# Adjacency-masked attention with a residual norm: two of twelve value blocks as split fp32r products

**Profile.** One profiled execution on the slowest core, in us unless ns is written; L12 is line 12 of the kernel. 1 busy time (PEld: TensorE's weight loads), 2 busy tenths in 40 slices (PEclk: granted clock), 3 DMA queues, 4 the chain that ended last, 5 costly groups with the idle time before them and its releaser, 6 DMA issues.

```text
span 949.2 us, 12481 instructions
## 1 busy us (share of the span) xinstructions
PE 920.5 (97%) x4104; PEld 771.9 (81%) x4104; DVE 744.4 (78%) x910; ACT 752.5 (79%) x786; POOL 684.9 (72%) x878
## 2 busy tenths in 40 slices
PE   7869999999999999999999999999999999999986
PEld 4558888888888888888888888888888888888875
DVE  4867788878877888788788778887887788878874
ACT  4786797797977977978879779779797797797872
POOL 0575867876878678768777786787687867876775
PEclk9989999999999999999999999999999999999999
DMA  9995776877778768768777787687777777876632
GB/s 364 320 258 184 241 259 207 270 223 255 224 250 255 236 209 277 237 229 247 236 255 234 231 256 257 210 269 220 259 223 249 253 237 213 272 238 224 216 78 53
DMA packets 91536, 223.76 MB, mean 236 GB/s; under 512 B 13584, under 2 KB 65616, under 8 KB 91472
## 3 DMA queue, kind: packets, MB, share of 16 engines
q1 hardware_dynamic: 90448, 219.83, 72.1%
q0 software_dynamic: 1024, 3.15, 1.4%
HBM read 163.64 MB, written 3.15 MB: 176 GB/s over the span
## 4 chain that ended last, share of the span: by engine, by line
PE 94%; DMA 2%; DVE 1%; issue 1%; SPq 1%; ACT 0%; POOLq 0%; DVEq 0%; POOL 0%
PE sum_ps L297 51%; PE score_ps L278 14%; PE score_ps L276 14%; PE score_ps L277 14%; DMA cols_of<-ring 2%; PE sum_ps L258 1%; PE sum_ps L304 1%; DVE ring L389 1%; SPq L207 1%; DVE ring L404 1%; DMA ring<-inputs_t_dram 0%; ACT ring L349 0%; ACT cols_of L358 0%; DVE exp_bias L399 0%; POOLq L75 0%
## 5 line engine op out<-in xcount | busy, mean ns | idle before, releaser
L525 POOL COPY cols_of<-ring 32x768 f32<-32x768 f32 x758 | 625.4, 825 | 217.3 <-DVE ring L404 186.0
L297 PE MATMUL sum_ps<-cols_of,values_sb 128*128 128x256 f32 x2304 | 587.1, 379 | 10.6 <-DMA cols_of<-ring 5.8
L297 PEld LDWEIGHTS sum_ps<-cols_of,values_sb 128*128 128x128 f32 x2304 | 435.3, 189 | 92.0 <-issue 6.3
L349 ACT ACTIVATE ring<-ring,exp_bias 128x1536 f32<-128x1536 f32 x192 | 301.7, 1572 | 154.1 <-DVE exp_bias L399 151.7
L404 DVE STREAM_TRANSPOSE ring<-ring 128x1536 f32<-128x1536 f32 x192 | 339.7, 1769 | 83.0 <-ACT ring L349 82.8
L389 DVE CUSTOM_DVE_ANT_0 ring<-score_ps,ring 128x1536 f32<-128x1536 f32 x192 | 333.4, 1736 | 46.1 <-PE score_ps L278 46.0
L276 PE MATMUL score_ps<-keys_hi,query_hi 128*128 128x512 f32 x576 | 328.7, 571 | 6.1 <-DVE unit_max L389 6.1
L342 ACT ACTIVATE ring<-ring 128x1536 f32<-128x1536 int32 x192 | 282.4, 1472 | 6.3 <-DMA ring<-adj_dram 6.3
L278 PE MATMUL score_ps<-keys_hi,query_lo 128*128 128x512 f32 x576 | 228.1, 396 | 0.0
L277 PE MATMUL score_ps<-keys_lo,query_hi 128*128 128x512 f32 x576 | 226.4, 393 | 0.0
L358 ACT ACTIVATE cols_of<-ring 32x768 f32<-32x768 f32 x197 | 165.9, 842 | 6.5 <-DVE ring L404 3.1
(11 more groups left out here) (24 smaller groups left out, 123.1 us busy)
## 6 DMA issues: line engine op xcount, KB each, us to landing
ring<-adj_dram SPq DMA_DIRECT2D x178, 768.0 KB, 5.8
cols_of<-ring SPq DMA_DIRECT2D x571, 96.0 KB, 2.2
ring<-adj_dram SPq DMA_DIRECT2D x7, 1536.0 KB, 18.2
ring<-inputs_t_dram SPq DMA_DIRECT2D x4, 768.0 KB, 11.4
xt_sb<-x_t_dram SPq DMA_DIRECT2D x24, 128.0 KB, 5.9
values_sb<-values_dram POOLq DMA_DIRECT2D x16, 192.0 KB, 16.2
x_sb<-x_dram SPq DMA_DIRECT2D x24, 128.0 KB, 6.1
out_dram<-out_sb SPq DMA_DIRECT2D x24, 128.0 KB, 6.1
```

What stands on the lines that cost most here:

```text
L297: last = pe.matmul(sum_ps[p % 2][:, 0, :], values_sb[:, k % CHUNKS, b, :], probs, start=q == 0 and b == 0, stop=q == STEPS - 1 and b == BL ...
L349: nc.scalar.activation(unit(g), unit(g), ACT.Exp, bias=exp_bias[:, p % 3, t : t + 1], scale=SCALE, accum_out=unit_sum[:, p % 3, t, c : c + ...
L525: last = nc.gpsimd.tensor_copy(turned(k, a, c), quadrant(k, a, c))
```

**Timings so far.**

- median of 3 runs: 951.3 us (950.98 to 951.74)
- profiled execution: 951.05 us, span 949.2 us
- TensorE (PE) busy: 920.5 us, 97%
- VectorE (DVE) busy: 744.4 us, 78%
- ScalarE (ACT) busy: 752.5 us, 79%
- GpSimd (POOL) busy: 684.9 us, 72%
- mean granted TensorE clock: 0.992

**Computes.**

```python
anchor_adj = jnp.einsum('md,de,ne->mn', xx_anchor, weight, input)   # xx_anchor is x
scores = jnp.where(adj > 0, anchor_adj, NEG_PAD)
atten = jax.nn.softmax(scores / TEMPERATURE, axis=1)
x = _layernorm(x + atten @ input, axis=-1)
```

**Modification.** The last two of the twelve blocks of a chunk, b = 10 and 11, are computed as three fp32r products of high and low parts. ScalarE copies their probabilities (128x512) to probs_hi, of which there is one, VectorE writes the rest back over them in place (probs_lo is cols_of itself under another type). The values' parts are made once, in the first four chunks. To find the memory, query_lo takes the place of xt_sb, the weight lies in cols_of, the output rows in x_sb, and summed_t has one buffer for two; loads and waits move with that.

```diff
+    SPLIT = 2
+    PLAIN = BLOCKS - SPLIT
...
-        values_sb = sb("values_sb", [P, CHUNKS, BLOCKS, P], F32)
+        values_sb, values_lo = twice("values", [P, CHUNKS, BLOCKS, P])
+
+        values_hi = sb("values_hi", [P, CHUNKS, SPLIT, P], F32R)
+        probs_hi = sb("probs_hi", [P, 8, SPLIT * Q], F32R)
...
-        cols_of = sb("cols_of", [P, TURNED, 2, 4, PART], F32)
+        cols_of, cols_lo = twice("cols_of", [P, TURNED, 2, 4, PART])
...
+        def split_columns(cols, k):
+            return cols[:, k % TURNED, :, :, PLAIN * Q :].rearrange("p t a m -> p (t a) m")
...
             def sum_values(s):
...
+                    if b < PLAIN:
+                        probs = cols_of[:, k % TURNED, :, :, b * Q : (b + 1) * Q].rearrange("p t a m -> p (t a) m")
+                        last = pe.matmul(to, values_sb[:, k % CHUNKS, b, :], probs, start=first, stop=end)
+                        continue
+                    if b == PLAIN:
+                        pe.wait_ge(probs_ready, k + 1)
+                        if k < CHUNKS:
+                            pe.wait_ge(values_ready, k + 1)
...
+                    pe.matmul(to, v_hi, p_hi, start=first, stop=False)
+                    pe.matmul(to, v_hi, p_lo, start=False, stop=False)
+                    last = pe.matmul(to, v_lo, p_hi, start=False, stop=end)
                 last.then_inc(steps_summed, 1)
...
+            def probs_high(k):
+                if by_dma(k):
+                    act.wait_ge(moved[k % TURNED], moves_landed(k))
+                act.wait_ge(pool_moved, k + 1)
+                act.wait_ge(act_moved, k + 1)
+                if k in HELPED:
+                    act.wait_ge(dve_moved, HELPED.index(k) + 1)
+                if k:
+                    act.wait_ge(steps_summed, CHUNK_STEPS * k)
+                nc.scalar.activation(probs_hi[:, :, :], split_columns(cols_of, k), ACT.Copy).then_inc(probs_hi_ready, 1)
...
             for g in range(ALL_UNITS):
                 exp(g)
+                if g % 2 and g >= 3:
+                    if g // 2 <= CHUNKS:
+                        values_high(g // 2 - 1)
+                    probs_high(g // 2 - 1)
                 if g + UNITS < ALL_UNITS:
                     mask(g + UNITS)
                 if g % 2 == 0 and g:
                     move(g // 2 - 1)
...
+            def probs_low(k):
+                dve.wait_ge(probs_hi_ready, k + 1)
+                nc.vector.tensor_tensor(split_columns(cols_lo, k), split_columns(cols_of, k),
+                                        probs_hi[:, :, :].bitcast(F32), ALU.subtract).then_inc(probs_ready, 1)
...
                     mask_scores(g + UNITS)
                     if g % UNITS == UNITS - 1:
                         bias(g // UNITS + 1)
+                if g % 2 == 0 and g >= 4:
+                    if g // 2 - 2 < CHUNKS:
+                        values_low(g // 2 - 2)
+                    probs_low(g // 2 - 2)
...
+            probs_low(ALL_CHUNKS - 2)
             norm(PAIRS - 2)
+            probs_low(ALL_CHUNKS - 1)
```

More of the change, by code:

```diff
@@ L78, in sb, with twice @@
             return ctx.enter_context(nc.sbuf_tensor(name, shape, dt))
+        def twice(name, shape):
+            at = nc.sbuf_base
+            plain = sb(name, shape, F32)
+            return plain, nc.alloc_sbuf_tensor_at(f"{name}_r", shape, F32R, offset=at)
         def psum(name, shape):
@@ L87, in gnn_attention_norm @@
         keys_lo = sb("keys_lo", [P, cols], F32R)
-        values_sb = sb("values_sb", [P, CHUNKS, BLOCKS, P], F32)
+        values_sb, values_lo = twice("values", [P, CHUNKS, BLOCKS, P])
+        values_hi = sb("values_hi", [P, CHUNKS, SPLIT, P], F32R)
+        probs_hi = sb("probs_hi", [P, 8, SPLIT * Q], F32R)
         ring = sb("ring", [P, SLOTS, 2, CHUNK], I32)
-        cols_of = sb("cols_of", [P, TURNED, 2, 4, PART], F32)
+        cols_of, cols_lo = twice("cols_of", [P, TURNED, 2, 4, PART])
         query_hi = sb("query_hi", [P, 2, 2 * P], F32R)
-        query_lo = sb("query_lo", [P, 2, 2 * P], F32R)
-        weight_sb = sb("weight_sb", [P, P], F32)
+        xt_sb, query_lo = twice("query_lo", [P, 2, 2 * P])
         identity = sb("identity", [P, P], F32)
-        xt_sb = sb("xt_sb", [P, 2, 2 * P], F32)
         x_sb = sb("x_sb", [P, 2, 2, P], F32)
-        out_sb = sb("out_sb", [P, 2, 2, P], F32)
-        summed_t = sb("summed_t", [P, 2, 2 * P], F32)
+        summed_t = sb("summed_t", [P, 2 * P], F32)
         unit_max = sb("unit_max", [P, 3, 2, CHUNKS], F32)
@@ L114, in gnn_attention_norm @@
         sum_ps = [psum(f"sum_ps{i}", [P, 2, 2 * P]) for i in range(2)]
+        weight_sb = cols_of[:, TURNED - 1, 0, 0, :P]
         inputs = ring[:, SLOTS - 2 :, :, :].bitcast(F32).rearrange("p s a n -> p (s a n)")
@@ L146, in gnn_attention_norm @@
         turned_back = sem("turned_back")
+        values_hi_ready = sem("values_hi_ready")
+        values_ready = sem("values_ready")
+        probs_hi_ready = sem("probs_hi_ready")
+        probs_ready = sem("probs_ready")
         denom_ready = sem("denom_ready")
@@ L181, in load_xt @@
             def load_xt(p):
-                sp.dma_start(xt_sb[:, p % 2, :],
-                             x_t[:, p * 2 * P : (p + 1) * 2 * P]).then_inc(xt_landed[p % 2], 16)
+                if p >= 2:
+                    sp.wait_ge(scores_made, UNITS * (p - 1))
+                sp.dma_start(xt_sb[:, p % 2, :], x_t[:, p * 2 * P : (p + 1) * 2 * P]).then_inc(xt_landed[p % 2], 16)
             def load_x(p):
+                if p >= 2:
+                    sp.wait_ge(out_stored[p % 2], 16 * (p // 2))
                 sp.dma_start(x_sb[:, p % 2, :, :], rows_of(x, p)).then_inc(x_landed[p % 2], 16)
@@ L210, in store @@
                 sp.wait_ge(normed, p + 1)
-                sp.dma_start(rows_of(out, p), out_sb[:, p % 2, :, :]).then_inc(out_stored[p % 2], 16)
-            sp.dma_start(weight_sb[:, :], weight_t).then_inc(weight_landed, 16)
+                sp.dma_start(rows_of(out, p), x_sb[:, p % 2, :, :]).then_inc(out_stored[p % 2], 16)
+            sp.dma_start(weight_sb, weight_t).then_inc(weight_landed, 16)
             load_inputs(0)
@@ L230, in _ @@
             load_x(1)
-            sp.wait_ge(query_ready, 1)
-            load_xt(2)
             for k in range(ALL_CHUNKS):
@@ L239, in _ @@
                     store(p - 2)
+                if c == 0 and p + 2 < PAIRS:
+                    load_xt(p + 2)
                 if c == 1 and p >= 2:
-                    sp.wait_ge(y_ready, p - 1)
                     load_x(p)
-                if c == CHUNKS - 1 and p + 3 < PAIRS:
-                    sp.wait_ge(query_ready, p + 2)
-                    load_xt(p + 3)
             store(PAIRS - 2)
@@ L257, in make_keys @@
                     pe.wait_ge(keys_ready, h - 1)
-                pe.matmul(sum_ps[h % 2][:, :, :].rearrange("p a n -> p (a n)"), weight_sb[:, :],
+                pe.matmul(sum_ps[h % 2][:, :, :].rearrange("p a n -> p (a n)"), weight_sb,
                           inputs[:, h * GROUP : (h + 1) * GROUP],
@@ L295, in sum_values @@
                 for b in (2 * j, 2 * j + 1):
-                    probs = cols_of[:, k % TURNED, :, :, b * Q : (b + 1) * Q].rearrange("p t a m -> p (t a) m")
-                    last = pe.matmul(sum_ps[p % 2][:, 0, :], values_sb[:, k % CHUNKS, b, :], probs,
-                                     start=q == 0 and b == 0, stop=q == STEPS - 1 and b == BLOCKS - 1)
+                    to = sum_ps[p % 2][:, 0, :]
+                    first, end = q == 0 and b == 0, q == STEPS - 1 and b == BLOCKS - 1
+                    if b < PLAIN:
[6 more added lines that the diff above has]
+                            pe.wait_ge(values_ready, k + 1)
+                    n = b - PLAIN
+                    v_hi = values_hi[:, k % CHUNKS, n, :]
+                    v_lo = values_lo[:, k % CHUNKS, b, :]
+                    p_hi = probs_hi[:, :, n * Q : (n + 1) * Q]
+                    p_lo = split_columns(cols_lo, k)[:, :, n * Q : (n + 1) * Q]
+                    pe.matmul(to, v_hi, p_hi, start=first, stop=False)
+                    pe.matmul(to, v_hi, p_lo, start=False, stop=False)
+                    last = pe.matmul(to, v_lo, p_hi, start=False, stop=end)
                 last.then_inc(steps_summed, 1)
@@ L304, in turn_back @@
                     last = pe.transpose(sum_ps[p % 2][:, 1, t * P : (t + 1) * P],
-                                        summed_t[:, p % 2, t * P : (t + 1) * P], identity[:, :])
+                                        summed_t[:, t * P : (t + 1) * P], identity[:, :])
                 last.then_inc(turned_back, 1)
@@ L359, in move, with values_high @@
                 last.then_inc(act_moved, 1)
+            def values_high(i):
+                act.wait_ge(values_landed[i], 16 * 4)
+                nc.scalar.activation(values_hi[:, i, :, :], values_sb[:, i, PLAIN:, :],
+                                     ACT.Copy).then_inc(values_hi_ready, 1)
+            def probs_high(k):
```

(29 more changed lines are left out.)

**Estimate beforehand.** TensorE was taken to set the pace; a pair gains 0.7 us from split products and loses 3 to 4 us to stalls, over 24 pairs about 60 us slower: 1005 us, range 970 to 1035.

**Outcome.** Change in run time: +40.9%.

The changed kernel takes 1340.6 us (1339.2 to 1341.9, 4 runs) against 951.5 us: 1.409 times as long, interval 1.407 to 1.411. 389 us over 96 chunks are 4.05 us a chunk.

A forecast was written before the change was run, and what follows sets the result against it.

The forecast's parts named there:

- TensorE sets the pace: Where the change acts, TensorE was taken as the bound: a step 1.53 us, a chunk 9.2 us.
- the split products give back 14 to 20 us: On TensorE, each split block saves 0.07 to 0.1 us, twice in 96 chunks; 0.7 us a pair.
- 0.35 us had been put as the most: On TensorE, three 256-column fp32r products per split block, at most 0.35 us, likelier 0.32, if weight loads hide.
- ScalarE, waiting with a single probs_hi for the sum of the chunk before, delays what stands behind it in its program: ScalarE's copy must wait until chunk k-1 is summed, ahead of the next mask; VectorE subtracts only after later work.
- TensorE wants the parts after five steps and three scores, 8.4 us: just in time: At the split product, TensorE needs the parts at 8.4 us; ScalarE and VectorE finish them at 8.0 us plus semaphores.
- The chain: From chunk k's start: copy, mask, exp, transpose, masking, subtraction, 8.0 us plus semaphores; 10.7 us once a pair.
- 2.3 us and another 1.2 us: Once a pair, the exp_bias wait stalls TensorE 2.3 us; rows' statistics on VectorE put perhaps 1.2 us into another chunk.
- a net loss of 2.3 to 3.3 us in each of 24 pairs: Over the whole kernel, a pair gains 0.7 us and loses 3 to 4 us: about 60 us slower.
- 0.6 and 0.65: Added work per chunk: one ScalarE copy of 128x512, about 0.6 us, and one VectorE subtraction, 0.65 us.

**Why the prediction had the side right and the size wrong.**

**What bounds the kernel.** It was forecast that TensorE sets the pace and that the split products give back 14 to 20 us. The first holds for the kernel before; the second was right in kind. In the trace after, three products of 256 columns follow each other at 0.12 us, so their weight loads, 0.19 us each, hide, and a step with two split blocks takes some 1.41 us against 1.56. That is about 0.15 us in each of 96 chunks, 14 us, the low end of the forecast: a split block costs 0.36 us, where 0.35 us had been put as the most.

**What bounds it afterwards.** It was forecast that ScalarE, waiting with a single probs_hi for the sum of the chunk before, delays what stands behind it in its program. This is the main cause: one wait, the one on the chunk's sums ahead of the mask, put alone into the kernel before made it 1203.2 us, with none of the new work; two buffers in place of one took a kernel with one split block from 1319.7 to 949.7 us; and with the mask put ahead of the copy, all work kept, the changed kernel took 986.0 us.

**The step that failed** is "TensorE wants the parts after five steps and three scores, 8.4 us: just in time". The chain was timed against one consumer, the split product at the end of the chunk, and that one waited for only 8.2 us in all, in four waits, all in the last 50 us: at no pair's boundary before that did it wait. But the chain passes the mask and masking, and masking has a consumer that comes much earlier: it frees the PSUM buffer for the scores, and TensorE wants this in the second step of the chunk. The copy starts about 0.1 us after a chunk's sums end; copy, mask and masking end about 4.1 us after it; TensorE has one step of work, 1.55 us. So it pauses for 2.54 us, not once or twice a pair but in nearly every chunk: 232.9 us in 92 pauses. A delay at the pair's boundary shows when the mask stands ahead of the copy, but smaller and at the scores again: one pause a pair of 1.2 us, some 26 us in all, where 2.3 us and another 1.2 us had been forecast for the split product. So the path that was priced cost next to nothing, and the sum built on it had the direction right partly by luck: the loss comes by another consumer of the same wait.

**A term that was missing** is the clock. After the pause of 2.54 us the granted clock was 0.52 for 3.52 us in one turn of the trace, the lower of its levels (1.2 and 2.4 GHz), and its mean over the run was 0.877. Over 1340 us that is 165 us of clock not granted, against 8 us before (0.992 over 949 us). The Trainium skill, "TensorE: Matmul & The Clock Gate", section "HAM oscillation — how this bites in real kernels", describes this pattern for waits on DMA: a wait in every tile, and each next tile starts at the lower clock. The trace agrees, with the wait on VectorE in place of DMA and one fall a chunk, 94 in the whole run. The short fp32r products are not what lowers it: in the runs at 986.0 and 949.7 us, which have them, the clock was 0.989 and 0.988.

**The sum.** From 951.5 us, 227 us of added pauses and about 157 us of added clock loss, less 14 us, make 1322 us; 1340.6 were measured. No run isolates the remaining 19 us, but a pause costs more than the idle time it shows, as the products around it no longer overlap. With the wait alone in the kernel before, the last score products of two successive steps start 1.56 us apart, and 3.75 us apart across a pause of 1.93 us: 0.26 us more than the idle. If that holds here, 92 pauses make 24 us, and the sum comes to 1346 us. The forecast's own terms, a net loss of 2.3 to 3.3 us in each of 24 pairs, add up to 1007 to 1031 us, so its 1005 us lay just under them.

**The added work** was sized well, 0.63 us a copy and 0.70 us a subtraction against 0.6 and 0.65, and is not the cause: with all of it and another order the kernel was 3.7% slower than before, not 41%.

**What to carry to other kernels.**

When an engine gets a new wait in the middle of an in-order program, list everything behind that wait, and time each thing against its own earliest consumer, not only against the consumer of the new operation: here the mask behind the copy was needed four steps before the copy's own result. A single buffer whose refill waits for the very engine that one feeds closes a ring; a second buffer, or the entries that others need put ahead of the wait, opens it. A pause that repeats in every turn is to be priced with the clock that follows it, and two pauses of nearly the same length can differ in that.

**What the runs showed of the hardware that was not expected.**

In the kernel with the wait alone, repeated pauses of 1.93 us left the mean granted clock at 0.972, 0.967, 0.946 and 0.928 in its four runs; pauses of 2.31 us, with one block split in place of two and still one probs_hi, brought it to 0.882, and those of 2.54 us in the changed kernel to 0.877. From the first to the last of these kernels, with the copy's 0.6 us more of pause, a chunk took about 1.4 us longer (137 us over 96 chunks). A turn of the kernel with the wait alone, from the run at 0.972, with the pause in the second stretch (us, then busy time and instructions of PE, PEld, DVE, ACT and POOL, granted clock, DMA share, GB/s):

```profile
609.38:611.20 1.82, 1.82 (x9) 1.29 (x7) 0.00 (x0) 1.43 (x2) 1.70 (x4) 1.00 0.64 154
611.28:613.21 1.93, 0.01 (x1) 0.00 (x0) 1.82 (x3) 1.93 (x3) 1.85 (x3) 1.00 0.76 150
613.21:617.86 4.65, 4.65 (x22) 3.89 (x22) 4.58 (x10) 4.33 (x5) 2.21 (x4) 1.00 0.80 320
```

The subtraction of VectorE, 128x512 from two operands in SBUF, took 0.70 us on average in the changed kernel and, the same instruction, 0.97 us with the mask ahead of the copy. Two of the latter, from its timeline, the first beside copies of GpSimd up to 505.03, the second with GpSimd's copies ended at 514.45:

```profile
502.48 2.55 POOL L590 COPY cols_of<-ring 32x768 f32<-32x768 f32 x3
...
504.31 1.27 DVE L473 TENSOR_TENSOR cols_of_r<-cols_of,probs_hi 128x512 fp32r<-128x512 f32 x1
...
507.58 6.87 POOL L590 COPY cols_of<-ring 32x768 f32<-32x768 f32 x8 [1.18 <-DVE ring L456]
...
515.24 0.69 DVE L473 TENSOR_TENSOR cols_of_r<-cols_of,probs_hi 128x512 fp32r<-128x512 f32 x1
```

1.27 us against 0.69 us. The Trainium skill, "GPSIMD Engine Reference", section "1. Specifications", says that GpSimd shares its SBUF interfaces with VectorE and that they contend where a VectorE instruction has two SBUF inputs; these two records agree. So do all 96 of this run: the 25 beside which no GpSimd instruction ran took 0.68 to 0.69 us, the other 71 took 1.08 us on average. No run here isolated it.
